# Cross attention: the even probability tiles are divided on GpSimd instead of VectorE, and GpSimd's weight splits are dealt out between the divisions

## The diff under test

VectorE keeps the reciprocal and no longer multiplies the even tiles. GpSimd does that by a tensor_tensor with the reciprocal spread over the row, in the order of the even units, behind its six splits of normed tiles. Behind the division of unit 0 it makes the first split of the next group's weights, behind units 2, 4, 6 and 8 one of the output weights each, behind 10, 12 and 14 one of the next group's weights each, and after the last division the two that are left.

```diff
 @block.gpsimd
+            def scale_prob(g, u):
+                sl = u % PSLOTS
+                pool.wait_ge(inverted, g * NU + u + 1)
+                pool.tensor_tensor(prob[:, sl], prob[:, sl], rden[:, sl:sl + 1].to_broadcast([P, SC]), ALU.mult).then_inc(even_ready, 1)
+
+            def split_wout(g, k):
+                pool.wait_ge(s.ld_wout, 16 * (g + 1))
+                split(pool, m, s.wout[:, k], s.wout_hi[:, k], s.wout_rest[:, k], wout_cut, wout_split, g * REP1 + k)
+
             def turn(g, last):
                 for n in range(NC):
...
                     split(pool, m, x, hi, rest, normed_cut, normed_split, g * NC + n)
-                pool.wait_ge(s.ld_wout, 16 * (g + 1))
-                for k in range(REP1):
-                    split(pool, m, s.wout[:, k], s.wout_hi[:, k], s.wout_rest[:, k], wout_cut, wout_split, g * REP1 + k)
+                for u in range(0, NU, 2):
+                    scale_prob(g, u)
+                    if 2 <= u < 2 + 2 * REP1:
+                        split_wout(g, u // 2 - 1)
+                    elif not last:
+                        split_cross_tile(pool, m, s, g + 1, 0 if u == 0 else u // 2 - REP1)
                 if not last:
-                    for n in range(NC):
+                    for n in range(NU // 2 - REP1, NC):
                         split_cross_tile(pool, m, s, g + 1, n)
...
 @block.vector
             def divide(g, u):
                 dve.reciprocal(rden[:, sl:sl + 1], den[:, sl:sl + 1]).then_inc(inverted, 1)
-                if u % 2 == 0:
-                    dve.wait_ge(inverted, g * NU + u + 1)
-                    dve.tensor_scalar(prob[:, sl], prob[:, sl], rden[:, sl:sl + 1], None, ALU.mult).then_inc(even_ready, 1)
```

## What the kernel has to compute

```python
q, k = _rmsnorm(hidden_states @ Wq.T, q_norm_w), _rmsnorm(ctx @ Wk.T, k_norm_w)   # per head
v = ctx @ Wv.T
scores = einsum('bhqd,bhkd->bhqk', q, repeat(k, 4)) / sqrt(128) + attention_mask
probs = softmax(scores)
out = einsum('bhqk,bhkd->bhqd', probs, repeat(v, 4)) ; return out @ Wo.T
...
x = _layernorm(x + xattn(x, ctx_4096, mask, ...))
```

## The kernel as it stood

| | |
|---|---|
| time, median | 1396.02 us (lowest 1395.61) |
| the profiled execution | 1396.16 us, its span 1394.3 us |
| PE (TensorE matmul) busy | 1204.4 us (86%) |
| DVE (VectorE) busy | 906.9 us (65%) |
| ACT (ScalarE) busy | 685.5 us (49%) |
| POOL (GpSimd) busy | 668.1 us (48%) |

### Its profile

The page is one execution under the profiler, slowest core; times in us unless marked ns, Lnnn a source line. Parts: engine busy times, 40 slices in busy tenths (PEclk is TensorE's granted clock), DMA queues, the critical chain, the costliest instruction groups (busy, mean ns, idle before and its releaser), DMA issues. The chain is left out here.

```text
span 1394.3 us, 20133 instructions
## 1 busy us (share of the span) xinstructions
PE 1204.4 (86%) x6044; PEld 893.3 (64%) x6044; DVE 906.9 (65%) x1596; ACT 685.5 (49%) x1451; POOL 668.1 (48%) x549
## 2 busy tenths in 40 slices
PE   7899776679999999999857898989999999989835
PEld 4445443457777777777635686867777777777624
DVE  2677354566876877777667848474757475756586
ACT  0655101247347356355315747565757575756522
POOL 0000004776678687693237737282818282736050
PEclk9899879799999999999968999999999999999956
DMA  9000000112112112120024011110101010200010
GB/s 357 37 0 0 0 1 0 39 52 69 61 58 85 62 58 83 61 67 30 30 86 149 8 39 38 38 38 30 45 23 53 15 60 8 68 0 30 0 34 31
DMA packets 29473, 67.71 MB, mean 49 GB/s; under 512 B 4800, under 2 KB 6528, under 8 KB 26880
## 3 DMA queue, kind: packets, MB, share of 16 engines
q1 hardware_dynamic: 27856, 64.51, 13.8%
q10 hardware_dynamic: 1584, 2.79, 0.6%
HBM read 66.04 MB, written 1.25 MB: 48 GB/s over the span
## 5 line engine op out<-in xcount | busy, mean ns | idle before, releaser
L76 PE MATMUL ps<-xT_hi,mx_win_hi 128*128 128x512 f32 x320 | 136.6, 427 | 0.0
L1175 DVE SCALAR_TENSOR_TENSOR mx_xc<-ps,mx_convw,mx_xc 128x510 f32<-128x510 f32 x144 | 107.2, 745 | 40.6 <-ACT mx_xc L1093 27.8
L1564 ACT ACTIVATE xa_prob<-xa_neg,xa_nmax 128x512 f32<-128x512 f32 x128 | 92.7, 724 | 79.2 <-DVE xa_nmax L1648 77.6
L78 PE MATMUL ps<-xT_hi,mx_win_rest 128*128 128x512 f32 x320 | 126.7, 396 | 0.0
L77 PE MATMUL ps<-xT_rest,mx_win_hi 128*128 128x512 f32 x320 | 126.6, 396 | 0.0
L93 POOL TENSOR_TENSOR mx_win_rest<-mx_win,mx_win_hi 128x512 fp32r<-128x512 f32 x80 | 116.0, 1449 | 6.3
L1648 DVE CUSTOM_DVE_ANT_0 xa_neg<-ps,xa_nmask 128x512 f32<-128x512 f32 x128 | 87.9, 687 | 46.1 <-PE ps L78 44.7
L91 POOL TENSOR_TENSOR mx_win_hi<-mx_win,zero 128x512 fp32r<-128x512 f32 x80 | 91.0, 1138 | 44.1 <-DMA mx_win<-in_win 25.0
L67 PE MATMUL ps<-ident,xa_prob 128*128 128x128 f32 x512 | 78.1, 275 | 39.4 <-DVE xa_probT_rest L1664 39.4
L91 POOL TENSOR_TENSOR xa_kT_hi<-xa_kT,zero 128x512 fp32r<-128x512 f32 x16 | 16.7, 1041 | 198.5 <-DVE xa_kT L1637 198.5
L1631 DVE TENSOR_TENSOR xa_neg_rest<-xa_neg,xa_sq_hi 128x512 fp32r<-128x512 f32 x48 | 51.4, 1070 | 83.8 <-ACT xa_sq_hi L1549 83.8
(11 more groups left out here) (290 smaller groups left out, 3430.4 us busy)
## 6 DMA issues: line engine op xcount, KB each, us to landing
mx_win<-in_win SPq DMA_DIRECT2D x80, 256.0 KB, 2.6
xa_win<-in_xwin SPq DMA_DIRECT2D x48, 256.0 KB, 2.6
mx_wout<-in_wout SPq DMA_DIRECT2D x8, 1024.0 KB, 4.8
xa_wout<-in_xwout SPq DMA_DIRECT2D x8, 1024.0 KB, 4.7
ctx<-in_ctx SPq DMA_DIRECT2D x1, 2048.0 KB, 13.9
xa_ctxT<-in_ctxT SPq DMA_DIRECT2D x2, 1024.0 KB, 7.4
wqkv<-in_wqkv ACTq DMA_DIRECT2D x4, 384.0 KB, 7.3
xT<-in_xT SPq DMA_DIRECT2D x4, 256.0 KB, 7.4
```

The source lines that it names most:

```text
L76: pe.matmul(out, a_hi, b_hi, start=start and n == 0, stop=False)
L78: last = pe.matmul(out, a_lo, b_hi, start=False, stop=stop and n == len(terms) - 1)
L1175: dve.scalar_tensor_tensor(out=acc[:, :, n:], in0=src[:, :, 0:S - n], scalar=s.convw[:, bass.ds(g, 1), j, KC - 1 - n], in1=acc[:, :, n:], ...
L1564: act.activation(prob[:, sl], neg[:, u % 2], ACT.Exp, scale=-1.0, bias=nmax[:, sl:sl + 1], accum_out=den[:, sl:sl + 1]).then_inc(exped, 1)
```

## Timing with the edit

Change in run time: -2.2%.

The changed kernel takes 1365.2 us (median, 1363.85 to 1365.85) against 1395.82 us of the kernel before, timed beside it: a ratio of 0.9783, 95% interval 0.9771 to 0.9796, that is 30.6 us less. One of the four executions of the kernel before took 1769.73 us, and the ratio is taken without it. The forecast was 1364.5 us.

The account below looks back on a forecast made before the run. TensorE sets the pace, stalled by VectorE's multiply ahead of the remainder: 0.8 x 39.4 = 31.5 us off 1396 gives 1364.5 us, 8 in 10 between 1350 and 1388.

Parts of the forecast that it names:

- the 39.4 us of waits: TensorE's transposes waiting for VectorE's remainder, 39 times over the eight groups; nearly all of it can go.
- a fifth: Taken off the 39.4 us for ScalarE nearly full and units with an extra copy and remainder, leaving 31.5 us.
- its first ground: ScalarE, 1.17 us idle in a pair before, would be nearly full after the change.
- The extra copy: Some units have an extra copy and remainder; with ScalarE nearly full, the reason for taking off a fifth.
- TensorE stalls once in most pairs of units: Where the change acts, transposes wait 1.08 us for an older unit's remainder behind VectorE's 1.13 us multiply.
- one sentence: VectorE's multiply averages 832 ns but took 1.13 us beside GpSimd's splits; that cost goes with it.
- a GpSimd that delivers late: Half of 64 divisions behind a 2.5 us split, TensorE waiting 1 us each: 1428 us; slower by over 2%: 0.06.
- a late start of some tenths costs nothing: GpSimd's division has about two TensorE iterations until its transposes, so starting some tenths late is free.
- 1.16 us for the division: GpSimd's added multiply, priced as the same engine's broadcast instruction of the same size.
- 3.6 us in all: GpSimd's pair, division plus one 1.16 + 1.30 us split; fits barely against about 4 us without the stall.

## Afterwards

### Why the prediction was right

**The cause.** TensorE's transposes waited for the remainder of an older unit, and VectorE did a multiply between the mask and that remainder. Taking this multiply off VectorE cut TensorE's waits for the remainder from 39.4 to 5.5 us, 33.9 us, and the time from 1395.82 to 1365.2 us, 30.6 us (ratio 0.9783, 0.9771 to 0.9796). Waits and time go together in the other kernels too: with only the splits rearranged and VectorE still dividing, the waits were 53.2 us (13.8 more) and the time 14.2 us more; with the old order and the later splits held back, 25.9 us (13.5 less) and 15.1 us less.

**The sum.** The prediction took the 39.4 us of waits as what could be gained, took off a fifth for a ScalarE nearly full and for the units with an extra copy and remainder, and forecast 1364.5 us. The measured 30.6 us are 78% of 39.4. The size was right, but that the fifth came out so closely is in part luck, since its first ground is not what the trace shows: ScalarE still idles 52.3 us behind masks after the change (77.6 us before). Of the 8.8 us that were not gained, 5.5 us are eight waits for the remainder that stay, one in each group, where TensorE has no further scores to do. The extra copy is there, but small: TensorE now waits 1.7 us for ScalarE's copy of V's tile, 0.2 us before. Some 1.8 us were not traced.

**Where the stall is.** The prediction said that TensorE stalls once in most pairs of units. It is 39 waits for 64 pairs, and by the timeline they lie in the second half of each group. There the order of TensorE's program has the transposes directly behind the scores; in the first half a block of V's projection stands between them, which gives the remainder more time. That this order is the reason is read from the program and was not tried by itself. One place in the trace agrees: in the pair ahead of which TensorE has the transposes of V's tile, 0.65 us, to do as well, the wait is 0.58 to 0.60 us instead of some 1.08 us.

**Two parts of the gain.** The prediction gave one sentence to the fact that VectorE's multiply took 1.13 us beside GpSimd's splits. It is about half of the gain as measured, and more by an estimate. With the old division on VectorE and the next group's splits held back until the last multiply, three late multiplies of a group fell to 0.49 us and the kernel took 1381.9 us, 15.1 us less than before. What the full change gains beyond that, some 15 us, is the multiply's own 0.49 us and one multiply that in seven of the eight groups still took 1.35 us beside a split of the output weights. No run parted these two; from TensorE's waits of 1.39 us behind that multiply, against 0.52 us in the group in which it took 0.49 us, I estimate some 6 us for it, so that interference would be some 21 of the 30.6 us, and some 9 us for the multiply's own time. So neither reading alone, "less work on VectorE" or "no more interference", gives the size.

**How the interference works.** In the kernel before, a subtraction on GpSimd from 937.93 to 939.23 ran beside the multiply from 938.38 to 939.51; in the kernel with the splits rearranged and VectorE still dividing, where one reciprocal released both, GpSimd's addition ended at 862.49 and the multiply at 862.77. Both times VectorE's multiply ends 0.28 us behind GpSimd's instruction, however long it had been under way; alone it takes 0.49 us. It does not slow in proportion; it is held until GpSimd is done. The hold works the other way too: where a multiply began 0.13 us ahead of an addition on GpSimd, it took 0.48 us and the addition 1.25 us instead of 1.04 us. VectorE's remainders, which read one operand from PSUM, take 0.66 to 0.69 us in both kernels, with or without a split beside them. The Trainium skill, "SBUF — State Buffer", section "SBUF: two separate sides", says that a VectorE operation in a two-port mode and a GpSimd operation take their shared port as an exclusive lock, and whichever comes second is blocked for the whole instruction. The two ends 0.28 us behind agree with that, and so does the addition of 1.25 us behind a multiply that came first; in the pair that one reciprocal released, the multiply's record begins 0.05 us before GpSimd's and yet it was the one held, so the records do not settle which came first there. No record here names the multiply's mode.

**GpSimd as the new bottleneck.** The prediction's rival was a GpSimd that delivers late, at 1428 us. With the multiply of the even tiles left out altogether the kernel took 1363.26 us (ratio 0.9760, 0.9736 to 0.9785), not distinguishable from 0.9783 with it, and TensorE waited for a division once, 0.3 us. A division of 1.04 us with one split of 1.04 + 1.29 us behind it, 3.37 us, fits in the 3.75 us between late even units. In the first units of a group it does not: there the divisions follow each other at 3.37 us with no wait between, so GpSimd is behind, and that TensorE still waited for a division only once bears out the prediction's step that a late start of some tenths costs nothing. The prediction had 1.16 us for the division, the mean of GpSimd's additions, and 3.6 us in all. That mean mixed additions of 1.03 to 1.05 us with about as many of 1.22 to 1.24 us, which began while a multiply was running on VectorE. The Trainium skill, "GPSIMD Engine Reference", section "Engine selection", says to put elementwise work of two inputs on VectorE because GpSimd takes about twice as long. Here 1.04 us against the 0.49 us of VectorE's multiply by one value per row agrees in size, and the slower engine was still the better place, since its time lay off the way.

**The dealing out.** It gains nothing by itself, but the division on GpSimd needs it: with all splits in one block behind the last division the kernel took 1434.05 us in one execution, and TensorE waited 47.7 us for the output weights' splits. Its waits for the remainder were 5.5 us there as well, so these went with the multiply and not with the dealing.

### What to carry to other kernels

Where one engine waits for another, look for what stands in that other's order ahead of the awaited instruction; moved to an engine with time, it can cost twice as much there and still be free, if it is delivered before its use. Read the spread of an instruction's durations, not the mean: 0.49 and 1.13 us for the same tile were one instruction alone and beside GpSimd, and the collisions fell where TensorE stalled. Work moved onto an engine with a fixed order must be interleaved with what that engine already does: in one block behind the last division the same splits made the kernel 69 us slower.

### What the runs showed of the hardware that was not expected

A VectorE multiply from SBUF to SBUF (0.49 us alone) ended 0.28 us behind the GpSimd instruction that ran beside it, for a GpSimd instruction that had begun 0.45 us before it (1.13 us in all) and for one that began 0.05 us after it by the records (1.37 us). That GpSimd instruction, an addition, lost nothing: it took 1.04 us, as in the changed kernel where no multiply runs beside it. GpSimd loses when it comes later: an addition that began 0.13 us after a multiply took 1.25 us, and the multiply 0.48 us. In the kernel before, one that began at 929.33, 0.81 us into a multiply that ran until 929.65, took 1.22 us. And in a wait of TensorE of 6.0 us the granted clock fell from 1.00 to 0.50, from 2.4 to 1.2 GHz; over the ten microseconds in which the wait ended it was 0.69, though TensorE was busy 9.73 us of them.
